# First attention: pair sums of two tiles joined on VectorE, maxima ahead dealt 2, 5, 5, and two GpSimd clears moved

**Profiler page.** The page is one execution under the profiler, slowest core; times in us unless marked ns, Lnnn a source line. Parts: engine busy times, 40 slices in busy tenths (PEclk is TensorE's granted clock), DMA queues, the critical chain, the costliest instruction groups (busy, mean ns, idle before and its releaser), DMA issues.

```text
span 857.1 us, 13846 instructions
## 1 busy us (share of the span) xinstructions
PE 779.7 (91%) x4602; PEld 459.1 (54%) x4602; DVE 616.6 (72%) x1623; ACT 506.3 (59%) x862; POOL 400.4 (47%) x446
## 2 busy tenths in 40 slices
PE   5889999999999988889999987889999999999986
PEld 2454444444454432488978854445645555554554
DVE  6878678687787875856337669877778777787555
ACT  3335666666656664345646545367777777776672
POOL 3506776676765773715251584655363142220221
PEclk9879999999999998989999998799999999999999
DMA  9300000000000000122222121000000000000001
GB/s 360 149 0 1 1 1 1 1 1 1 1 1 1 2 1 1 43 72 85 79 68 67 34 76 37 25 13 1 1 1 2 1 2 1 1 1 1 2 1 50
DMA packets 14539, 25.35 MB, mean 30 GB/s; under 512 B 3174, under 2 KB 9192, under 8 KB 14344
## 3 DMA queue, kind: packets, MB, share of 16 engines
q1 hardware_dynamic: 11798, 18.85, 6.4%
q0 software_dynamic: 2048, 4.20, 1.6%
q10 hardware_dynamic: 626, 1.43, 0.5%
HBM read 15.03 MB, written 9.44 MB: 29 GB/s over the span
## 4 chain that ended last, share of the span: by engine, by line
PE 63%; DVE 21%; ACT 6%; issue 5%; POOL 4%; DMA 1%; ACTq 0%; SPq 0%; POOLq 0%; DVEq 0%
PE ps L1632 7%; PE ps L1717 6%; PE ps L1303 6%; PE ps L1311 5%; PE ps L1278 5%; DVE ps L2491 4%; PE ps L1697 4%; DVE mx_part L2494 3%; PE ps L1603 3%; PE ps L1319 3%; PE ps L1267 3%; ACT pt L873 2%; DVE mx_part L2008 2%; DVE cT L2031 2%; PE ps L1585 2%
## 5 line engine op out<-in xcount | busy, mean ns | idle before, releaser
L2008 DVE TENSOR_REDUCE mx_part<-ps 128x1 f32<-128x512 f32 x256 | 163.7, 682 | 59.5 <-PE ps L1278 58.8
L1075 ACT ACTIVATE pt<-ps 128x1024 f32<-128x1024 f32 (+1 forms) x160 | 149.7, 938 | 71.4 <-PE ps L1697 70.0
L873 ACT ACTIVATE pt<-ps 128x512 f32<-128x512 f32 x256 | 141.2, 596 | 75.7 <-PE ps L1303 66.3
L1632 PE MATMUL ps<-rounded 128*128 128x128 f32 (+2 forms) x352 | 125.3, 390 | 13.3 <-DVE mx_part L2491 5.0
L2491 DVE CUSTOM_DVE_ANT_0 ps<-ps,wm 128x128 f32<-128x128 f32 (+3 forms) x256 | 119.7, 517 | 21.1 <-PE ps L1632 19.8
L1303 PE MATMUL ps<-rounded 100*128 100x512 f32 x256 | 121.4, 486 | 12.1 <-ACT pt L873 10.8
L825 ACT ACTIVATE rounded<-ps 128x512 fp32r<-128x512 f32 (+3 forms) x160 | 94.4, 592 | 58.3 <-PE ps L1267 20.0
L711 POOL TENSOR_SCALAR_AFFINE_SELECT pt<-pt 128x512 f32<-128x512 f32 x64 | 39.9, 635 | 190.1 <-ACT pt L1075 190.1
L1697 PE MATMUL ps<-rounded 128*128 128x512 f32 (+2 forms) x352 | 116.9, 372 | 0.7 <-ACT rounded L825 0.7
L1278 PE MATMUL ps<-rounded 98*128 98x512 f32 x256 | 104.2, 429 | 3.4 <-DVE mx_part L2008 2.7
L2494 DVE TENSOR_REDUCE mx_part<-ps 128x1 f32<-128x512 f32 x128 | 82.3, 686 | 26.7 <-PE ps L1632 26.6
(11 more groups left out here) (303 smaller groups left out, 1292.6 us busy)
## 6 DMA issues: line engine op xcount, KB each, us to landing
wm<-in_wm SPq DMA_DIRECT2D x1, 4896.0 KB, 16.1
to_experts<-kstage SPq DMA_DIRECT2D x6, 512.0 KB, 4.7
of_experts<-pt SPq DMA_DIRECT2D x12, 256.0 KB, 2.0
kstage<-to_experts SPq DMA_DIRECT2D x10, 256.0 KB, 2.7
wm<-in_experts SPq DMA_DIRECT2D x1, 1540.0 KB, 7.5
x<-in_x SPq DMA_DIRECT2D x4, 256.0 KB, 6.0
out<-x SPq DMA_DIRECT2D x4, 256.0 KB, 2.3
early<-in_wo ACTq DMA_DIRECT2D x1, 512.0 KB
```

The costliest lines, as they stand in the source:

```text
L873: nc.scalar.activation(pt0(k, i), ps[:, ST0_BANKS[i % 2], :], ACT.Exp, scale=SCALE0).then_inc(exp_done, 1)
L1075: nc.scalar.activation(pt[:, 4 * (t % 2) + 2 * g:4 * (t % 2) + 2 * g + 2, 0:w], ps[:, ST1_BANKS[2 * g]:ST1_BANKS[2 * g] + 2, 0:w], ACT.Exp ...
L1632: ins = mm(bank[:, o:o + w], queries1(u, i), keys[:, 0:w], start=(o == 0), stop=(o == parts[-1][1]))
L2008: v.tensor_reduce(mx_part[u % 2][:, o:o + 1], ps[:, max_bank(u, n), :], AX_X, ALU.max).then_inc(max_done, 1)
```

**Starting point.**

| | before |
|---|---|
| median of 3 runs | 858.7 us (858.63 to 861.57) |
| profiled execution, its own time | 858.91 us |
| span of the profile | 857.1 us |
| TensorE matmul busy | 779.7 us (91%) |
| VectorE busy | 616.6 us (72%) |
| ScalarE busy | 506.3 us (59%) |
| GpSimd busy | 400.4 us (47%) |
| chain that ended last | PE 63%, DVE 21%, ACT 6%, issue 5%, POOL 4% |

**Computes.**

```python
# first attention: 8 heads, latent keys and values
scores = jnp.einsum('bhsd,bhtd->bhst', q, k) * scale
attn = jax.nn.softmax(scores, axis=-1)
o = jnp.einsum('bhst,bhtd->bhsd', attn, v_c)
...
# second attention: 16 heads of 8, rope, causal
scores = jnp.where(causal, scores, jnp.finfo(scores.dtype).min)
attn = jax.nn.softmax(scores, axis=-1)
out = jnp.einsum('bhqk,bhkd->bhqd', attn, v)
```

**Modification.** In units 0 to 6 VectorE adds pair sum 1 into pair sum 0 (`quad_sum`, four adds at step 5, after two maxima), and TensorE multiplies that sum of four tiles by ones once, at step 6, where it had multiplied pair 0 at step 3 and pair 1 at step 5. Three groups of matmuls are left of four; the last unit keeps four. The pair-sum buffers rotate accordingly, and GpSimd's pair 2 waits for `quad_sum`. The maxima of the unit after next are dealt 2, 5 and 5 to steps 5, 6 and 7 where they were dealt 4, 4 and 4. In the second attention the first clear of a key stack waits until VectorE has split the first maxima; two gathers go ahead of the masks; and the second clear goes behind the third mask.

```diff
-    for k in range(5, TS):
-        slots[k] = [(u + 2, 4 * (k - 5) + i) for i in range(4)]
+    for k, n, w in ((5, 0, 2), (6, 2, 5), (7, 7, 5)):
+        slots[k] = [(u + 2, n + i) for i in range(w)]
...
-DEN0_AT = {3: 0, 5: 1, 7: 2}
+DEN0_AT = [{3: 0, 5: 1, 7: 2} if u == U0 - 1 else {6: 1, 7: 2} for u in range(U0)]
+N_DEN = [NPAIR if u == U0 - 1 else NPAIR - 1 for u in range(U0)]
+DEN_END = [sum(N_DEN[:u + 1]) for u in range(U0)]
+DEN_UPTO = [[DEN_END[u] - NPAIR + j + 1 for j in range(NPAIR)] for u in range(U0)]
+QUAD0_AT = 5
...
         def sums(u, j):
-            return pair_sum[j % 2 + (2 if u >= SUMS_MOVE else 0)]
+            i = (u + (j % 2 if u == U0 - 1 else j in (1, 2))) % 2
+            return pair_sum[i + (2 if u >= SUMS_MOVE else 0)]
...
             def pair_adds(u, j):
-                G = u * NPAIR + j
                 for i in range(HQ):
                     pool.wait_ge(exp_done, (u * TS + 2 * j + 1) * HQ + i + 1)
-                    if i == 0 and G >= 2:
-                        pool.wait_ge(den_mm, G - 1)
+                    if i == 0 and u and j < 2:
+                        pool.wait_ge(den_mm, DEN_UPTO[u - 1][j + 2])
+                    if i == 0 and j == 3:
+                        pool.wait_ge(den_mm, DEN_UPTO[u][1])
+                    if j == 2:
+                        pool.wait_ge(quad_add, u * HQ + i + 1)
...
+            pool.wait_ge(m1_split, 2)
             nc.gpsimd.memset(key_stack1[1].rearrange("p r n -> p (r n)").bitcast(F32), 0.0).then_inc(keys_zero[1], 1)
-            nc.gpsimd.memset(key_stack1[0][:, :, 0:CH].bitcast(F32), 0.0).then_inc(keys_zero[0], 1)
+            gather(2, range(2))
             for k in range(7):
                 mask(0, k)
-                if k < 3:
-                    gather(2, [(0,), (1,), (2, 3)][k])
+                if k == 2:
+                    nc.gpsimd.memset(key_stack1[0][:, :, 0:CH].bitcast(F32), 0.0).then_inc(keys_zero[0], 1)
+                if 1 <= k < 3:
+                    gather(2, [k + 1])
...
             def denominators(u, pp, j):
-                if j == 0 and u:
+                first = 0 if u == U0 - 1 else 1
+                if j == first and u:
                     pe.wait_ge(rden_ok, 4 * u)
-                pe.wait_ge(pair_add, (u * NPAIR + j + 1) * HQ)
+                if j == 1 and u < U0 - 1:
+                    pe.wait_ge(quad_add, (u + 1) * HQ)
+                else:
+                    pe.wait_ge(pair_add, (u * NPAIR + j + 1) * HQ)
                 for i in range(HQ):
-                    ins = mm(ps[ctx_rows(pp, i), DEN_BANK, :], ones[:, 0:DC], sums(u, j)[i], start=(j == 0), stop=(j == NPAIR - 1))
+                    ins = mm(ps[ctx_rows(pp, i), DEN_BANK, :], ones[:, 0:DC], sums(u, j - first if j == first else j)[i],
+                             start=(j == first), stop=(j == NPAIR - 1))
                 ins.then_inc(den_mm, 1)
...
+            def quad_sum(u, i):
+                dve.wait_ge(pair_add, (u * NPAIR + 1) * HQ + i + 1)
+                v.tensor_tensor(sums(u, 0)[i], sums(u, 0)[i], sums(u, 1)[i], ALU.add).then_inc(quad_add, 1)
...
                 for k in range(5, TS):
-                    pieces(k, 0, 1, 2, 3, 4)
+                    pieces(k, 0, 1)
+                    if u < U0 - 1 and k == QUAD0_AT:
+                        quad_sum(u, 0)
+                        quad_sum(u, 1)
+                    pieces(k, 2, 3, 4)
+                    if u < U0 - 1 and k == QUAD0_AT:
+                        quad_sum(u, 2)
+                        quad_sum(u, 3)
```

More of the change, by code:

```diff
@@ L372, in build @@
             sem, ("cq_mm", "cq_hi", "cq_lo", "kv_mm", "kv_done", "ckv_mm", "ckv_done"))
-        cq_copied, ctx_T, rden_ok, pair_add, den_mm, bias_add = map(sem, ("rden_ok", "cq_copied", "ctx_T", "pair_add", "den_mm", "bias_add"))
+        cq_copied, ctx_T, rden_ok, pair_add, quad_add, den_mm, bias_add = map(sem, ("rden_ok", "cq_copied", "ctx_T", "pair_add", "quad_add", "den_mm", "bias_add"))
         v_copied, ctx1_T, ctx1_turn = map(sem, ("v_copied", "ctx1_T", "ctx1_turn"))
@@ L657, in _ @@
             pool.wait_ge(prep_mm, 4)
-            pool.wait_ge(den_mm, U0 * NPAIR)
+            pool.wait_ge(den_mm, DEN_END[U0 - 1])
             nc.gpsimd.memset(v1[:, :, :, :, DH:DH + 1], 1.0).then_inc(v_ones, 1)
@@ L1391, in unit0 @@
                         denominators(u - 1, 1 - pp, NPAIR - 1)
-                    if k in DEN0_AT:
-                        denominators(u, pp, DEN0_AT[k])
+                    if k in DEN0_AT[u]:
+                        denominators(u, pp, DEN0_AT[u][k])
                     turn(k, 0)
@@ L2026, in context_rden @@
                 if q == 0:
-                    dve.wait_ge(den_mm, (u + 1) * NPAIR)
+                    dve.wait_ge(den_mm, DEN_END[u])
                     if u:
@@ L2038, in last_sums @@
                         dve.wait_ge(pair_add, (u * NPAIR + j) * HQ)
-                        dve.wait_ge(den_mm, u * NPAIR + j - 1)
+                        dve.wait_ge(den_mm, DEN_UPTO[u][j - 2])
                     v.tensor_tensor(sums(u, j)[i], pt0(0, i), pt0(1, i), ALU.add).then_inc(pair_add, 1)
@@ L2111, in unit0 @@
                     quick_rstd(0)
-                    dve.wait_ge(den_mm, SUMS_MOVE * NPAIR - 1)
+                    dve.wait_ge(den_mm, DEN_END[SUMS_MOVE - 1])
                     for c in range(QH):
```

**After the run.** Change in run time: +1.6%.

| | before | after |
|---|---|---|
| median | 858.66 us (857.13 to 861.57) | 872.35 us (870.98 to 878.46) |
| ratio | | 1.0156, 95% interval 1.0125 to 1.0187 |
| span of the profile | 857.1 us | 869.2 us |

What follows compares the result with a forecast made beforehand. TensorE's stream was taken to set the pace in the first attention, with stalls at steps 3 and 6. From 858.7 us, 2 came off there and 3.5 in the second attention: 853 us, between 845 and 864.

Steps and rivals of the forecast that it cites:

- The stalls named: First attention, TensorE: step 3 waiting for VectorE's reciprocals; step 6, exponentials waiting for GpSimd's third pair sum, 5.00 us of adds.
- The gain from the group taken out: First attention, seven units: one group of eight records, 1.06 us, and a 0.17 us wait removed; about 1 us gained.
- its loss to the later start: First attention: GpSimd's third pair sum waits for VectorE's first add, its 5.00 us start later, largely spending about 1 us.
- The 0.3 us a unit: First attention: the net gain left after GpSimd's later start, 2 us in all.
- the price of VectorE's adds: First attention, step 5: four adds of 0.685 us, 2.74 us a unit, in place of two maxima.
- the other side: First attention: VectorE's and GpSimd's adds exclude each other, each unit grows about 1.3 us, 864 us; slower given 0.26.
- the forecast size: Second attention, first split: most of TensorE's 4.90 us wait goes, less two gathers ahead of the first mask; 3.5 us.

**Why the prediction was wrong.**

**The outcome.** Forecast were 853 us, between 845 and 864; measured 872.35 us, slower by 1.6%. The main cause: in each of seven units VectorE adds four pairs of tiles in SBUF while GpSimd adds tiles in SBUF too, and the two engines hold each other up. The adds of VectorE that lay beside GpSimd's went from 0.68 us to 1.75, GpSimd's four from 5.0 to 6.2, TensorE stood 16.3 us in all waiting for VectorE's sum, and a unit grew by 2.2 us on average. With VectorE's second operand read from PSUM in six of the seven units, and every instruction in its place (a probe, which leaves pair sum 1 out of those denominators), the adds took 0.680 us, GpSimd's four 5.02, units were as long as before the change, and the kernel took 858.08 us, 14.3 us less than the changed one.

**The stalls named were there.** The prediction put the pace on TensorE's stream, with a stall at GpSimd's third pair sum. Over five units that pair sum moved from 7.2 us behind the join of the maxima to 9.5 on average, 2.3 us later, and the unit grew by 2.2 us.

**The gain from the group taken out fits the count, and so does its loss to the later start.** The prediction counted about 1 us gained before step 5 by dropping one denominator group, and largely spent by GpSimd's later start. In the run with the operand from PSUM, where nothing collides, five units show both: from the end of pair 2 to the next join 27.5 us on average where it was 28.5, so 1.0 us gained; from the join to the end of pair 2 8.2 us where it was 7.2, so 1.0 us spent. Five units together came out equal, 178.1 and 178.2 us. The 0.3 us a unit that the prediction kept did not remain. That the gain is that of the dropped group is inferred; the new deal of the maxima lies in the same stretch and was not run alone.

**The step that failed** is the price of VectorE's adds: 2.74 us a unit was taken from an add of 0.685 us that had run while GpSimd stood idle, and the sum let these adds and GpSimd's 5.00 us run side by side. In the changed kernel VectorE's four took 4.66 to 5.2 us and GpSimd's four 6.2. The trace of before held the counter-evidence, one GpSimd add of 5.09 us beside 3.28 us of VectorE's adds in SBUF, and the prediction put it in its sentence on the other side instead of in the sum. The Trainium skill, SBUF — State Buffer, section Who interferes with whom, states the rule: a VectorE instruction with two SBUF inputs contends with a GpSimd instruction that reads SBUF, and one with at most one SBUF input, outside the two-port modes, does not. The runs agree with both halves: 1.75 us with two inputs in SBUF beside GpSimd's adds, 0.680 with one of them in PSUM.

**Even the other side was sized too small.** It had this mechanism, and said 1.3 us a unit and 864 us, without showing how 2.74 us of adds come to 1.3. Of five units three grew by 1.6 to 1.8 us at a granted clock of 1.00, and two by 2.9 and 3.1 us, where the clock averaged 0.96: a fall of the clock behind TensorE's wait, about 1.4 us of TensorE's busy time each, stood in no part of the forecast. The other side counted GpSimd's later end only. It left out that the kernel puts the denominators at step 6 ahead of the scores, so that the wait for VectorE's last add, 2.25 us in units 1 and 2, held up what stands behind it. But taking that wait away does not bring the time back. With GpSimd's pair 2 held back until VectorE was done, the waits for the sum fell from 16.3 to 1.4 us, the waits for exponentials grew from 9.4 to 17.8, and the kernel took 874.75 us: GpSimd's late end binds right behind. With the denominators moved to step 7 the wait was gone too and the kernel took 882.42 us, but there GpSimd's pair 3 waited for TensorE and the clock fell further, so that run does not settle it.

**The second attention came out with the forecast size, in part by luck.** 3.5 us were counted for moving the clears behind VectorE's split: most of a wait of 4.90 us, less a delay by two gathers put ahead of the first mask. The part alone gained 3.5 us by the ratio 0.9959 (0.9932 to 0.9986), that is, between 1.2 and 5.8 us. In the profiles the way from the split to the end became 6.7 us shorter. 4.25 us of it are the wait, which fell from 4.90 to 0.65 us. The prediction had nothing for the clock: over the 47 us from the split on it averaged 0.82 before and 0.93 with the clears moved. No delay by the gathers shows in the total. The split of 4.43 us, which had ended only as GpSimd's second clear did, took 0.18 us with the clears out of its way. The same section of SBUF — State Buffer in the Trainium skill lists `tensor_scalar`, which this split is, among the operations that can hold the pair of ports that the two engines share; the trace agrees, 4.43 against 0.18 us.

**What to carry to other kernels.**

An add moved to VectorE is priced by where its operands lie and by what GpSimd does in that stretch, not by its duration elsewhere: 0.68 us alone, 1.75 us beside GpSimd's adds, and GpSimd's own grow from 1.27 to about 1.7 us. A median over both kinds hides this; read the single instructions. If one odd row of a trace shows two engines excluding each other, and the change puts the same pair of operations side by side once a unit, that row belongs in the sum. Where a waiting instruction is moved and the time does not follow, look for the next limit right behind it, and at the granted clock, before blaming the order.

**What the runs showed of the hardware that was not expected.**

A wait of the same length had two prices: the clock fell behind one and not behind the other. The denominators stood behind 2.25 us of idleness in unit 1 and in unit 2 of the changed kernel; windows of both (PE, PEld, DVE, ACT, POOL busy, then the granted clock):

```profile
128.20:130.20 2.00, 1.93 (x9) 0.30 (x9) 1.12 (x2) 0.06 (x1) 2.00 (x2) 0.50 0.00 0
...
166.30:168.40 2.10, 2.03 (x15) 1.14 (x16) 1.12 (x2) 0.58 (x2) 2.10 (x2) 1.00 0.00 0
```

In unit 1 the clock was granted at 0.50 behind the wait, the lower of its two levels (1.2 GHz), and the eight records took 1.93 us; in unit 2 it stayed at 1.00 and they took 1.06. From the end of pair 2 to the next join unit 1 then needed 28.8 us and unit 2 27.3. Why the one wait cost the clock and the other did not stays open.
